# Matrix-LSTM block on one Trainium2 core: where batch 2's row maxima come from, where the second gate chain stands, and how many scan groups there are

**Profiler page.** One profiled execution on the slowest core, in us unless ns is written; L12 is line 12 of the kernel. 1 busy time (PEld: TensorE's weight loads), 2 busy tenths in 40 slices (PEclk: granted clock), 3 DMA queues, 4 the chain that ended last, 5 costly groups with the idle time before them and its releaser, 6 DMA issues.

```text
span 174.9 us, 3686 instructions
## 1 busy us (share of the span) xinstructions
PE 159.9 (91%) x1194; PEld 129.9 (74%) x1194; DVE 134.2 (77%) x363; ACT 104.2 (60%) x360; POOL 77.5 (44%) x91
## 2 busy tenths in 40 slices
PE   7797899996999799999799999998999999999663
PEld 5554667784779578878687878877898898899552
DVE  0975928845936798888969649799899997888594
ACT  2375489655176948577577747577497776714430
POOL 2004214431530773528381918285656754724300
PEclk9999999999579999999999999999999999999999
DMA  5999990002920430789171304820753510210105
GB/s 150 359 349 355 357 338 15 4 0 83 309 91 4 183 116 6 189 321 302 39 235 65 120 4 90 316 83 2 197 226 124 177 63 0 66 60 0 60 0 180
DMA packets 19850, 24.64 MB, mean 141 GB/s; under 512 B 1348, under 2 KB 18040, under 8 KB 19832
## 3 DMA queue, kind: packets, MB, share of 16 engines
q1 hardware_dynamic: 18600, 23.19, 41.2%
q10 hardware_dynamic: 1232, 1.22, 2.2%
HBM read 20.16 MB, written 4.25 MB: 140 GB/s over the span
## 4 chain that ended last, share of the span: by engine, by line
PE 75%; DVE 9%; ACT 9%; issue 4%; DMA 2%; DVEq 0%; ACTq 0%
PE bank_a L876 14%; PE bank_f L910 13%; PE bank_n L889 10%; PE bank_n L891 8%; PE bank_n L890 8%; PE bank_x L782 8%; PE bank_f L811 5%; ACT QT L590 2%; DMA X<-in_x 2%; PE bank_f L818 2%; ACT D L636 2%; PE bank_n L861 2%; DVE xn L356 1%; ACT D L637 1%; DVE bst L347 1%
## 5 line engine op out<-in xcount | busy, mean ns | idle before, releaser
L391 DVE TENSOR_TENSOR D<-bank_a,D 128x384 f32<-128x384 f32 x64 | 32.5, 550 | 16.9 <-PE bank_a L876 13.5
L291 POOL TENSOR_SCALAR_AFFINE_SELECT D<-D 128x512 f32<-128x512 f32 x32 | 20.3, 635 | 45.5 <-ACT D L637 45.5
L876 PE MATMUL bank_a<-QT,KT 64*128 64x256 f32 (+1 forms) x256 | 30.3, 356 | 0.0
L636 ACT ACTIVATE D<-m_all,cols 128x256 f32<-128x256 f32 x52 | 26.1, 501 | 5.7 <-DMA m_all<-m_scratch 5.7
L876 PEld LDWEIGHTS bank_a<-QT,KT 64*128 64x128 f32 x256 | 22.5, 190 | 8.3 <-issue 5.7
L910 PE MATMUL bank_f<-w_ffn,x2T 128*128 128x256 f32 x116 | 28.3, 386 | 0.3 <-issue 0.3
L282 POOL TENSOR_TENSOR V<-ctx_in,G 128x512 f32<-128x512 f32 x16 | 16.7, 1042 | 25.8 <-DMA ctx_in<-in_ctx 21.6
L889 PE MATMUL bank_n<-V,D 128*128 128x65 f32 x128 | 25.6, 282 | 0.0
L297 POOL TENSOR_TENSOR hsc<-hn,scale_g 128x512 f32<-128x512 f32 x15 | 20.0, 1337 | 11.8 <-DVE hn L412 11.8
L890 PE MATMUL bank_n<-V,D 128*128 128x65 f32 x128 | 25.2, 279 | 0.0
L891 PE MATMUL bank_n<-V,D 128*128 128x65 f32 x128 | 25.2, 279 | 0.0
(11 more groups left out here) (105 smaller groups left out, 266.1 us busy)
## 6 DMA issues: line engine op xcount, KB each, us to landing
m_all<-m_scratch SPq DMA_DIRECT2D x13, 512.0 KB, 4.6
X<-in_x SPq DMA_DIRECT2D x16, 256.0 KB, 7.1
ctx_in<-in_ctx SPq DMA_DIRECT2D x16, 256.0 KB, 5.7
out<-X SPq DMA_DIRECT2D x15, 256.0 KB, 2.2
KT<-in_ctxT SPq DMA_DIRECT2D x12, 256.0 KB, 7.7
KT<-in_ctxT ACTq DMA_DIRECT2D x4, 256.0 KB, 6.8
cb<-in_cb SPq DMA_DIRECT2D x1, 448.0 KB, 7.7
out<-X SPq DMA_DIRECT2D x2, 128.0 KB, 2.0
```

The costliest lines, as they stand in the source:

```text
L291: nc.gpsimd.affine_select(out=diag, in_=diag, compare_op=ALU.is_ge, fill=0.0, base=0, pattern=[[0, 4], [1, P]], channel_multiplier=-1).the ...
L391: nc.vector.tensor_tensor(D[n % 3][:, h, 0:DW], bank_a[h % 2][:, 0:DW], D[n % 3][:, h, 0:DW], ALU.mult).then_inc(c_done, 1)
L636: nc.scalar.activation(D[u][:, h, 0:S], m, ACT.Exp, bias=cols[:, g, 0, 0, r:r + 1], scale=-1.0)
L876: last = nc.tensor.matmul(bank_a[v][:, lo:hi], KT[r, n % NK, h // 2, blk * P:(blk + 1) * P], QT[r, n % NQ, h // 2, blk * P:S], start=True, ...
```

**Old kernel.**

| what | value |
| --- | --- |
| median of 3 runs | 181.08 us (176.62, 181.08, 184.8) |
| profiled execution | 176.65 us, span of the profile 174.9 us |
| mean granted TensorE clock | 0.98 |
| TensorE busy | 159.9 us, 91% of the span |
| VectorE / ScalarE / GpSimd busy | 77% / 60% / 44% |
| chain that ended last | PE 75%, DVE 9%, ACT 9%, issue 4%, DMA 2% |

**Computes.**

```python
x = x + tanh(g_xattn) * xattn(layernorm(x), ctx, ctx, ...)   # q = layernorm(x), k = v = ctx
x = x + tanh(g_ffn) * (layernorm(x) @ sign(weight).T)
# in xattn, heads of 64:
ig = concat(q, k, v) @ igate_kernel + igate_bias
fg = concat(q, k, v) @ fgate_kernel + fgate_bias
cs = cumsum(log_sigmoid(fg))
log_D = where(causal, cs_s - cs_t, -inf) + ig_t
max_log_D = max(log_D, axis=-1)
C = (qh @ kh.T) / 8 * exp(log_D - max_log_D)
h = (C / (max(abs(sum(C)), exp(-max_log_D)) + 1e-6)) @ vh
out = (h - mean(h)) * rsqrt(var(h) + 1e-5) * outnorm_scale
```

**Change tried.** Batch 2's maxima are stored to DRAM and loaded back like those of the later batches, in place of the two `spread_m(2, ...)` calls; the store waits in the sync queue behind `load_k(7)`, ahead of `load_ctx(3)`. The scan groups become four: the last takes batches 11 to 15, and its chain runs one turn of the loop later. The second group's bias, forget gate, sums, scan and turning stand earlier in the order of their engines, and `copy_cols(1)` stands ahead of `norm_square(0)` and `head_rsqrt(0)`. The PSUM and buffer waits are fitted to this.

```diff
 NG = 3 * NH
-GROUPS = ((0, 3), (3, 7), (7, 11), (11, 15), (15, 16))
+GROUPS = ((0, 3), (3, 7), (7, 11), (11, 16))
 NGRP = len(GROUPS)
-R = 4 * NH
+R = 5 * NH
 NQ = 10
...
         def ps_m(n, h):
-            return bank_n[1 if n in (1, 2) else 0][:, h // 2 if n else 1 - h // 2, :].rearrange("p (h s) -> p h s", h=2)
+            return bank_n[n][:, h // 2 if n else 1 - h // 2, :].rearrange("p (h s) -> p h s", h=2)
         def place(n):
...
         def chain(n, part):
-            return {3: 2, 7: 3, 9: 4}.get(n - part)
+            return {3: 2, 8: 3}.get(n - part)
         block = es.enter_context(nc.Block())
...
                 sp.wait_ge(m_saved[place(n)[0]], 16)
-                if n > 4:
+                if n > 3:
                     sp.wait_ge(d_done, 4 * (n - 1))
...
             load_k(7)
+            save_m(0)
+            load_m(2)
             load_ctx(3)
...
             norm1(8)
+            gate_bias(1)
             tanh_half(1)
...
             decay(1, 1)
-            gate_bias(1)
+            log_forget(1)
             stats1(10)
-            log_forget(1)
             norm1(9)
...
             decay(1, 3)
+            running_max(1)
             norm1(10)
-            running_max(1)
             head_max(0)
...
                     need(act, num_done, n - 2)
-                    if n >= 3:
-                        act.wait_ge(m_in[n % 2], 16 * ((n - 1) // 2))
-                if n < 3:
+                    if n >= 2:
+                        act.wait_ge(m_in[n % 2], 16 * (n // 2))
+                if n < 2:
                     act.wait_ge(m_spread, 2 * n + h // 2 + 1)
-                m = ps_m(n, h)[:, h % 2, :] if n < 3 else m_all[n % 2][:, h, :]
+                m = ps_m(n, h)[:, h % 2, :] if n < 2 else m_all[n % 2][:, h, :]
                 nc.scalar.activation(D[u][:, h, 0:S], m, ACT.Exp, bias=cols[:, g, 0, 0, r:r + 1], scale=-1.0)
...
             copy_qT(7)
+            soft_forget(1)
+            copy_rows(7)
+            copy_qT(8)
             row_rsqrt(9, 9, -1)
             decay_exp(2, 0)
-            soft_forget(1)
-            copy_rows(7)
+            copy_gates(7)
             decay_exp(2, 1)
-            copy_qT(8)
-            copy_gates(7)
             row_rsqrt(10, 10, -1)
+            copy_a(1)
             decay_exp(2, 2)
-            copy_a(1)
             copy_rows(8)
...
             squares(0)
+            copy_cols(1)
             copy_gates(8)
...
             head_rsqrt(0)
-            copy_cols(1)
             copy_qT(9)
...
                     pe.wait_ge(qT_copied, 4)
-                elif n == 2:
-                    pe.wait_ge(d_done, 8)
                 for v in range(2):
...
                     pe.wait_ge(v_done, n + 1)
-                    if n == 1:
-                        pe.wait_ge(d_done, 12)
+                    if n < 2:
+                        pe.wait_ge(d_done, 4 * (n + 1))
                     need(pe, hn_done, n - 1)
...
             gates(7)
-            spread_m(2, 0)
             turn_x(8)
-            spread_m(2, 2)
             values(0, 0)
...
             scores(1, 2)
+            summed_gates(1)
             values(0, 2)
-            summed_gates(1)
+            gates(8)
             values(0, 3)
-            gates(8)
+            turn_cols(1)
+            turn_gates(8)
             scores(2, 0)
-            turn_gates(8)
-            turn_cols(1)
             turn_x(9)
...
```

**Outcome.** New time over old: 0.968, so faster.

The changed kernel takes 170.22 us (median of 6 runs, 169.64 to 170.72). Against six runs of the kernel before, the three from ahead of the change among them, the ratio is 0.968, with a 95% interval of 0.963 to 0.973.

The account below looks back on a forecast made before the run. TensorE was taken to bound the kernel from about 30 us; 1.9 + 1.6 + 1.57 + 3.0 = 8.1 us saved, 3.5 us expected back, from the profiled 176.65 us gives 172 us, range 168 to 178.

Parts of the forecast that it names:

- The wait goes and the clock holds: TensorE at 44 to 50 us: without the idle gap ahead, 6.00 us of work at clock 0.50 take 3.0; the uncertain term.
- The wait goes because the copy no longer stands behind the head's square: TensorE's wait for the copy of the turned sums: 1.60 us saved, as copy and second chain come sooner.
- The spreading matmuls are worth 1.9 us: Batch 2's two spreading calls on TensorE, recorded at 1.13 and 1.03 us, counted as 1.9 us because their edges overlap other matmuls.
- The fifth group is worth 1.57 us: Four scan groups instead of five: the last chain's sums and turning leave TensorE, 1.57 us.
- the sum of 8.1 us: All savings on TensorE together: 1.9 + 1.6 + 1.57 + 3.0 us, before anything comes back.
- 3.5 us come back: ScalarE and VectorE have less time for batches 2 and 3: new short TensorE waits, plus a possible clock fall, 3.5 us.
- The new transfer does not matter: Batch 2's store and load take some 1.5 and 4.6 us after about 20.0 us; its exponentials start at 33 us.
- The way to the slower side: Sync queue stands 13 to 20 us, loads start 7 us later, TensorE idles, clock falls twice: 185 us; slower, chance 0.06.

**Why the prediction was right, and where its sum was off.**

The forecast was 172 us in a range of 168 to 178, faster by over 2%; measured were 170.22 us and a ratio of 0.968. The main cause is the place of one copy and the clock behind it: with the copy of the turned sums put back alone behind the head's square and root, TensorE waits 0.85 us, the granted clock over the next stretch falls from 1.00 to 0.53, and the kernel takes 173.26 us, 3.0 us of the gain lost. The rest is work that left TensorE: put back alone, the spreading matmuls cost 1.4 us and the fifth scan group 1.1 to 1.5 us by the medians. Together that is 5.5 to 5.9 us, where the ratio gives a gain of 5.7 us.

- *The wait goes and the clock holds; 6.00 us of work at 0.50 then take 3.0.* Right, and on size for the profiled execution. The same run of TensorE calls took 14.66 us before and 11.67 us after. That idleness was the reason was shown by filling the wait with matmuls whose results nothing reads: nothing came sooner, yet the clock stayed at 1.00 and the run of calls took 11.65 us. The Trainium skill, in "TensorE: Matmul & The Clock Gate", section "What's actually happening", says that the gate on this engine's clock is set by how busy the engine has been; the filled wait agrees, with 1.00 in place of 0.50.
- *The wait goes because the copy no longer stands behind the head's square and the whole second chain starts sooner.* Right, and it takes both. With the copy put back behind the head's square, the chain still early, the wait was 0.85 us; with the copy alone moved ahead in the kernel before it was 0.39 us, as the copy then waited for the turning on TensorE, and the kernel had a ratio of 0.989.
- *The spreading matmuls are worth 1.9 us.* Near: put back alone they cost 1.78 us of TensorE in the stretch where they stand. The totals, 171.16 against 169.78 us on one chip, differ by 1.4 us, and cannot tell that from 1.9.
- *The fifth group is worth 1.57 us.* Open: put back alone, it made the kernel 171.32 us, 1.1 to 1.5 us more by the medians and 1.9 us by the ratios. Without it the larger last group waits for its maxima longer, 3.38 us on ScalarE against 2.36 us at most before, and TensorE waits 0.38 us behind that.
- *Of the sum of 8.1 us, 3.5 us come back through new waits of batches 2 and 3 and through a clock that may still fall.* This is the step that failed. From one profiled execution to the other, 176.65 to 169.64 us, the kernel gained 7.0 us, so 1.1 us came back. From 28 to 50 us no wait of TensorE exceeds 0.43 us after, and the mean granted clock was 0.99 to 1.00 in all six runs. What came back lies mostly elsewhere: waits for VectorE's layer norm around 79 and 88 us (1.08 and 0.35 us after, 0.94 us before), the 0.38 us for the last group's maxima, and 0.3 us by which TensorE was late at 31 us. Against these, a wait of 0.58 us in front of the fifth group's turning went, which the sum had not counted; some 0.4 us of the balance were not traced. The starting point was high as well: the four runs of the kernel before that the ratio uses average 175.9 us, and against them 5.7 us were gained.
- *The new transfer does not matter.* Right: the load for batch 2 was issued at 21.26 us, and its exponentials started at 33.77 us with no wait for it.
- *The way to the slower side: the sync queue stands from 13 to 20 us and the loads behind come late.* The queue did stand, from 13.2 to 19.87 us, but it cost nothing that shows: TensorE reached the gate projection at 31 us no sooner in the kernel whose queue does not stand, with the spreading matmuls back (31.19 us), than in the one whose queue stands and whose copy was put back (31.19 us as well), and its later waits for the layer norm (1.24 and 0.55 us) are no shorter.

Not settled: what beside its length makes a gap cost the clock. With the copy put back, a gap of 0.85 us did and one of 0.89 us, 15 us later in the same execution, did not.

**What to carry to other kernels.**

Look at the granted clock by stretch before pricing a wait of TensorE: the wait of 1.60 us here cost 3.0 us more behind it. A small copy on another engine, queued behind work that did not need to go first, was the larger part of it: moved ahead alone, it left 0.39 us. To find out whether such a wait or its clock is dear, fill it with matmuls that nothing reads: what the calls behind it then gain is the clock's share. And before calling a term mis-sized, time it in the stretch where it stands: the spreading matmuls cost 1.78 us there, while the totals, with runs of one kernel up to 1.8 us apart, said 1.4.

**What the runs showed of the hardware.**

A VectorE operation of eight elements per partition can take as long as GpSimd's operation beside it. VectorE's timeline of the changed kernel, then GpSimd's:

```profile
77.27 1.05 DVE L409 SCALAR_TENSOR_TENSOR zed<-ssq,nsq 128x8 f32<-128x8 f32 x1
```

```profile
77.25 1.04 POOL L284 TENSOR_TENSOR V<-ctx_in,G 128x512 f32<-128x512 f32 x1
```

The same two in the kernel with five groups put back, where GpSimd waited 0.91 us for its load:

```profile
76.95 0.17 DVE L409 SCALAR_TENSOR_TENSOR zed<-ssq,nsq 128x8 f32<-128x8 f32 x1
```

```profile
77.88 1.04 POOL L284 TENSOR_TENSOR V<-ctx_in,G 128x512 f32<-128x512 f32 x1 [0.91 <-DMA ctx_in<-in_ctx]
```

Overlapping, the small operation took 1.05 us and ended with GpSimd's (78.32 and 78.29 us); ahead of it, 0.17 us. In the changed kernel TensorE then waited for the layer norm that follows on VectorE:

```profile
79.02 0.66 PE L784 MATMUL bank_x<-ca,xn 128*128 128x128 f32 x4 [1.08 <-DVE xn L358]
```

With five groups that wait is absent. So a load that landed a little later spared TensorE 1.08 us. This can be why the profiled execution with five groups, 169.66 us, was level with the changed kernel and below its own other four (171.28 to 171.97 us); of those no trace was kept. In the kernel before the two operations met as well, at 83.27 us and again for 1.05 us, ahead of TensorE's wait of 0.94 us. The Trainium skill, in "SBUF — State Buffer", section "SBUF: two separate sides", says that VectorE operations with two inputs in SBUF and GpSimd operations that read SBUF lock one pair of ports against each other for a whole instruction; the inputs of both operations here lie in SBUF, and the 1.05 us against 0.17 agree.

A second thing: gaps of about the same length were followed by either clock. In the second recorded execution of the changed kernel (169.77 us) TensorE idled 1.49 us ahead of 79.56 us, and the clock stayed at 1.00; in the one recorded of the kernel before with its wait filled (178.79 us) it idled 1.49 us ahead of 82.52 us, and from 85 to 90 us the clock was 0.50. What tells them apart was not tried.
